# Expert units of the first gated MLP carried across the borders of the attention loop

## The diff under test

Every body now runs 48 slots. The list is read one unit further on: slot 0 is the first step of a body's second unit, the last six slots are the first unit of the next body together with the down products of the body's own last unit. The first unit of all is computed in the front (steps -6 to -1: its gate product before the routing's transposes back, its first hidden product in the middle of the routing on VectorE). The last body is a copy outside the loop, where the last six slots hold only what is left of the last unit. The split of a body's second weights moves from the first score tiles to the stretch of the key and query splits and transposes, and the split at the body's end is left out in the last body.

```diff
--- before.py
+++ after.py
@@ -102,8 +102,8 @@
 
 
 
-SLOTS = 50
-PLACES = dict(w1=0, w2=32, start=1, qkv=1, rope=4, split0=5, split1=3, qt=(2, 5, 7), p1=(1, 3, 5, 7, 9),
+SLOTS = 48
+PLACES = dict(w2=32, start=1, qkv=1, rope=4, split0=5, split1=3, qt=(2, 5, 7), p1=(1, 3, 5, 7, 9),
               p0=0, negm=2, nt=2, av=1, ot=1, ao=2, wo=1)
 
 
@@ -124,23 +124,28 @@
     experts(PLACES["rope"])
     body.append(("split", 0))
     experts(PLACES["split0"])
+    body.append(("w", 1))
     body.append(("split", 1))
     experts(PLACES["split1"])
+    body.append(("wl", 3))
     for g in range(HKV):
         body.append(("kt", g))
+    body.append(("wl", 4))
     for i in range(HQ // 2):
         body.append(("qt", i))
         if i in PLACES["qt"]:
             experts(1)
+        if i == 3:
+            body.append(("wl", 5))
     experts(PLACES["p0"])
     for n in range(len(P1)):
         body.append(("p1", n))
 
-        for j, at in ((1, PLACES["w1"]), (2, PLACES["w2"])):
-            if n == at:
-                body.append(("w", j))
-            if n in (at + 2, at + 5, at + 8):
-                body.append(("wl", 3 * j + (n - at - 2) // 3))
+        at = PLACES["w2"]
+        if n == at:
+            body.append(("w", 2))
+        if n in (at + 2, at + 5, at + 8):
+            body.append(("wl", 6 + (n - at - 2) // 3))
         if n % 11 in PLACES["p1"]:
             experts(1)
     body.append(("negm", 0))
@@ -433,12 +438,11 @@
 
         def issued_before_p2():
 
-            gates = ups = downs = 0
+            gates, ups, downs = 2, 2, 0
             for k in range(BEFORE_P2):
-                n, s = divmod(k, 6)
-                gates += s in (0, 3)
-                ups += s in (1, 4)
-                downs += s in (2, 5) and n > 0
+                gates += k % 6 in (0, 3)
+                ups += k % 6 in (1, 4)
+                downs += k % 6 in (2, 5)
             return gates, ups, downs
 
         def lend_bank(eng, b, n):
@@ -546,7 +550,7 @@
 
         def expert_step(i, k, who, eng, b, last=False):
 
-            n, s = divmod(k, 6 if i == 0 else 4)
+            n, s = divmod(k + 6, 6) if i == 0 else divmod(k, 4)
             if i == 1:
                 todo = {0: [("g", n + 2, 0), ("silu", n + 2)],
                         1: [("u", n + 2, 0), ("product", n + 2)],
@@ -554,9 +558,9 @@
                         3: [("down", n, 1), ("hi", n + 2), ("lo", n + 2), ("add", n, 0), ("add", n, 1)]}[s]
                 if last:
                     todo = [step for step in todo if step[1] < 8]
-            elif n == 8:
-                todo = {0: [("hi", 15), ("lo", 15), ("down", 7, 0)],
-                        1: [("down", 7, 1), ("add", 7, 0), ("add", 7, 1)]}[s]
+            elif n == 8 and last:
+                todo = {0: [("lo", 15)], 1: [], 2: [("down", 7, 0)], 3: [("add", 7, 0)], 4: [],
+                        5: [("down", 7, 1), ("add", 7, 1)]}[s]
             else:
                 todo = {0: [("g", n, 0), ("silu", 2 * n)],
                         1: [("u", n, 0), ("product", 2 * n)],
@@ -566,8 +570,6 @@
                         5: [("down", n - 1, 1), ("hi", 2 * n + 1), ("add", n - 1, 1)]}[s]
                 if s == 0 and n > 0:
                     todo = [("lo", 2 * n - 1)] + todo
-                if s == 5 and n == 7:
-                    todo.remove(("hi", 15))
             for what, a, *r in todo:
                 if a < 0:
                     continue
@@ -588,6 +590,7 @@
 
         STATS = (22, 25, 28)
         MOE_FIRST, MOE_STEPS = range(-8, 0), 4 * 8
+        FFN_FIRST = range(-6, 0)
 
         def bodies(eng):
 
@@ -704,7 +707,7 @@
             for b in range(B):
                 dve_low(eng, f, b)
 
-        def dve_route(eng, f, link):
+        def dve_route(eng, f, link, between=None):
 
             E, top = 7 + f, 3 - f
             cmp = gcmp if f == 0 else gcmq
@@ -734,6 +737,8 @@
             lower = tri_s[:, 0:E, 0:E].rearrange("p (o i) j -> p o i j", o=1).to_broadcast([P, T, E, E])
             eng.tensor_tensor(c0, other, mine, ALU.is_gt)
             link(eng.tensor_tensor(c1, other, mine, ALU.is_equal))
+            if between:
+                between()
             link(eng.tensor_tensor(c1, c1, lower, ALU.mult))
             link(eng.tensor_tensor(c0, c0, c1, ALU.add))
             link(eng.tensor_reduce(gsc[:, :, 0:E], c0, AX.X, ALU.add))
@@ -808,9 +813,8 @@
                 load_expert(sp, 0, b, 2)
                 place_negm(b)
             load_expert(sp, 0, B - 1, 1)
-            load_expert(sp, 0, B - 1, 2)
             place_negm(B - 1)
-            sp.wait_ge(XS[0]["split"], NE + 1)
+            sp.wait_ge(XS[0]["split"], NE)
             load_expert(sp, 1, 0, 0)
             sp.wait_ge(hm_ready, B)
             sp.dma_start(wq2[:, :], w_qkv2).then_inc(l2_in, 16)
@@ -864,13 +868,16 @@
             act.activation(gh[1][:, :, :], graw[:, 1], ACT.Copy).then_inc(gate1_set, 1)
             act_logits(act, 0)
             act_route(act, 0)
+            for k in FFN_FIRST:
+                expert_step(0, k, "act", act, 0)
             act.wait_ge(rstd_ready, B + 1)
-            with act.Fori(0, B) as b:
+            for b, last in bodies(act):
                 for name, k in BODY1:
                     if name == "x":
-                        expert_step(0, k, "act", act, b)
+                        expert_step(0, k, "act", act, b, last)
                     elif name == "w":
-                        split_weights("act", act, 0, b, k)
+                        if k == 1 or not last:
+                            split_weights("act", act, 0, b, k)
                     elif name == "qkv":
 
                         bank = wait_full(act, RING1, 0, b, (name, k))
@@ -1013,12 +1020,15 @@
             pool.wait_ge(gate1_set, 1)
             pool.tensor_tensor(gl[1][:, :, :], graw[:, 1], gh[1][:, :, :].bitcast(F32), ALU.subtract)\
                 .then_inc(gates_set, 1)
-            with pool.Fori(0, B) as b:
+            for k in FFN_FIRST:
+                expert_step(0, k, "pool", pool, 0)
+            for b, last in bodies(pool):
                 for name, k in BODY1:
                     if name == "x":
-                        expert_step(0, k, "pool", pool, b)
+                        expert_step(0, k, "pool", pool, b, last)
                     elif name == "wl":
-                        split_weights("pool", pool, 0, b, k // 3, k % 3)
+                        if k < 6 or not last:
+                            split_weights("pool", pool, 0, b, k // 3, k % 3)
                     elif name == "rope":
 
                         wait_done(pool, RING1, 0, b, ("qkv", NT - 1))
@@ -1121,12 +1131,14 @@
             dve_low(dve, 0, 2)
             dve_low(dve, 0, 3)
             dve.wait_ge(late_in, 80)
-            dve_route(dve, 0, link)
-            with dve.Fori(0, B) as b:
+            dve_route(dve, 0, link, lambda: expert_step(0, -5, "dve", dve, 0))
+            for k in FFN_FIRST[2:]:
+                expert_step(0, k, "dve", dve, 0)
+            for b, last in bodies(dve):
                 chain = Chain(dve, dve_body1, CHAIN1 * b)
                 for name, k in BODY1:
                     if name == "x":
-                        expert_step(0, k, "dve", dve, b)
+                        expert_step(0, k, "dve", dve, b, last)
                     elif name == "rope":
 
                         wait_done(dve, RING1, 0, b, ("qkv", NT - 1))
@@ -1206,7 +1218,7 @@
                     elif name == "norm":
                         dve.wait_ge(ssq_ready, NT * b + NT)
                         dve.tensor_scalar(ve2[:, :], ssq[:, :], 1.0 / D, EPS, ALU.mult, ALU.add).then_inc(ve2_ready, 1)
-                        dve.wait_ge(XS[0]["acc_done"], 16 * b + 18)
+                        dve.wait_ge(XS[0]["acc_done"], 16 * b + (18 if last else 16))
                         mine = acc[:, bass.ds(NT * b, NT), :]
                         chain(dve.tensor_tensor(mine, mine, x1[:, :, :], ALU.add))
                         dve.wait_ge(r2_ready, b + 1)
@@ -1318,15 +1330,18 @@
             pe.sem_inc(y_full, KEEP)
             pe.wait_ge(ident_in, 16)
             pe_front(pe, 0)
+            expert_step(0, FFN_FIRST[0], "pe", pe, 0)
             pe_logits_back(pe, 0)
+            for k in FFN_FIRST[1:]:
+                expert_step(0, k, "pe", pe, 0)
             pe.wait_ge(pool_set, 4)
             pe.wait_ge(weights_set, 1)
-            with pe.Fori(0, B) as b:
+            for b, last in bodies(pe):
                 for name, k in BODY1:
                     if name == "x":
                         if k == BEFORE_P2:
                             return_banks(pe, b)
-                        expert_step(0, k, "pe", pe, b)
+                        expert_step(0, k, "pe", pe, b, last)
                     elif name == "qkv":
                         if k == 0:
                             pe.wait_ge(xc_in, 32 * b + 32)
```

## The computation

```python
def _expert_ffn(x, w1, wg, w2):
    return jax.nn.silu(x @ w1) * (x @ wg) @ w2
...
xn = _layernorm(x, axis=-1)
x = x + _L0_attn_ref(xn, ...) + _L0_ffn_ref(xn, ...)
# _L0_ffn_ref: shared expert + 7 routed experts (top 3), D = H = 256
output = _expert_ffn(x, Ws1, Wsg, Ws2)
for e in range(NUM_ROUTED):
    w_e = jnp.sum(topk_probas * (topk_idxs == e), axis=-1)
    output = output + _expert_ffn(x, W1[e], Wg[e], W2[e]) * w_e[..., None]
```

## The kernel as it stood

| | before |
|---|---|
| median of 3 runs | 880.95 us (878.64 to 881.11) |
| profiled execution | 877.0 us |
| its span | 875.4 us |
| granted TensorE clock, mean | 0.977 |
| TensorE matmul busy | 783.5 us (90%) |
| VectorE busy | 553.7 us (63%) |
| ScalarE busy | 382.6 us (44%) |
| GpSimd busy | 371.2 us (42%) |
| TensorE share of the chain that ended last | 66% |

### One profiled run, no edit

How to read it: one execution, slowest core, us unless ns; L and a number is a source line. 1 busy time by engine, 2 the same in 40 slices (tenths; PEclk the granted TensorE clock), 3 DMA queues, 4 the chain that set the end, 5 groups by cost and what they waited for, 6 DMA issues and landing times.

```text
span 875.4 us, 16080 instructions
## 1 busy us (share of the span) xinstructions
PE 783.5 (90%) x5208; PEld 617.1 (70%) x5208; DVE 553.7 (63%) x1099; ACT 382.6 (44%) x686; POOL 371.2 (42%) x308
## 2 busy tenths in 40 slices
PE   3799989799989799989799989789999958999995
PEld 2578737688837687837687727568888846888885
DVE  7868814568814668804668814579768784755755
ACT  4352285362285351285351384343543424444442
POOL 6424332524342523332533432134544425856855
PEclk9999999999999999999999999899999987999998
DMA  6201010101010101010001000400010001101100
GB/s 225 85 1 37 2 40 1 50 1 37 1 39 1 50 1 37 1 39 1 2 1 37 3 19 1 168 19 19 18 36 18 1 1 48 51 24 72 48 24 24
DMA packets 12088, 28.08 MB, mean 32 GB/s; under 512 B 2112, under 2 KB 4736, under 8 KB 11776
## 3 DMA queue, kind: packets, MB, share of 16 engines
q1 hardware_dynamic: 10448, 24.29, 8.0%
q0 software_dynamic: 576, 2.10, 0.7%
q10 hardware_dynamic: 1008, 0.88, 0.3%
HBM read 16.57 MB, written 2.10 MB: 21 GB/s over the span
## 4 chain that ended last, share of the span: by engine, by line
PE 66%; issue 11%; DVE 10%; POOL 7%; ACT 2%; DMA 2%; SPq 1%; DVEq 0%; POOLq 0%; ACTq 0%
PE PS L421 40%; PE PS L1397 5%; PE PS L1366 4%; PE PS L1387 4%; PE PS L1497 3%; PE PS L1518 3%; PE PS L1364 2%; POOL hid_l L531 2%; PE PS L1351 1%; DVE xn L619 1%; DVE hid_t L525 1%; DVE st L608 1%; DMA qT<-negT 1%; DVE oTs L1186 1%; POOL rt L1027 1%
## 5 line engine op out<-in xcount | busy, mean ns | idle before, releaser
L531 POOL TENSOR_TENSOR hid_l<-hid_t,hid_h 128x512 fp32r<-128x512 f32 x96 | 132.3, 1378 | 284.2 <-ACT hid_h L518 283.9
L421 PE MATMUL PS<-xTh,Wh 128*128 128x512 f32 x384 | 165.4, 431 | 18.8 <-DVE hid_t L525 13.8
L421 PE MATMUL PS<-xTh,Wl 128*128 128x512 f32 x384 | 153.6, 400 | 0.0
L421 PE MATMUL PS<-xTl,Wh 128*128 128x512 f32 x384 | 153.1, 399 | 0.0
L518 ACT ACTIVATE hid_h<-hid_t 128x512 fp32r<-128x512 f32 x96 | 60.6, 632 | 175.3 <-DVE hid_t L525 140.0
L543 DVE SCALAR_TENSOR_TENSOR acc<-PS,comb,acc 128x256 f32<-128x256 f32 x256 | 108.8, 476 | 40.8 <-PE PS L421 37.1
L421 PE MATMUL PS<-Wh,hid_h 128*128 128x256 f32 x384 | 114.7, 299 | 8.3 <-POOL hid_l L531 8.2
L512 ACT ACTIVATE hid_t<-PS 128x512 f32<-128x512 f32 x96 | 57.1, 595 | 132.0 <-PE PS L421 131.9
L525 DVE TENSOR_TENSOR hid_t<-hid_t,PS 128x512 f32<-128x512 f32 x96 | 65.7, 684 | 76.8 <-PE PS L421 75.3
L1173 DVE TENSOR_REDUCE mx<-PS 128x1 f32<-128x384 f32 (+3 forms) x176 | 104.0, 634 | 8.6 <-PE PS L1366 8.3
L421 PE MATMUL PS<-Wl,hid_h 128*128 128x256 f32 x384 | 108.9, 283 | 0.0
(11 more groups left out here) (223 smaller groups left out, 1515.2 us busy)
## 6 DMA issues: line engine op xcount, KB each, us to landing
wraw<-w_ffn_dram SPq DMA_DIRECT2D x9, 768.0 KB, 4.3
wraw<-w_moe_dram SPq DMA_DIRECT2D x8, 384.0 KB, 3.2
acc<-x_dram SPq DMA_DIRECT2D x4, 512.0 KB, 7.2
xc_h<-xTh SPq DMA_DIRECT2D x4, 512.0 KB, 3.2
xc_l<-xTl SPq DMA_DIRECT2D x4, 512.0 KB, 3.8
traw<-w_tern_dram SPq DMA_DIRECT2D x1, 2048.0 KB, 9.2
xd_h<-xTh SPq DMA_DIRECT2D x4, 512.0 KB, 3.2
xd_l<-xTl SPq DMA_DIRECT2D x4, 512.0 KB, 3.8
```

The costliest lines, as they stand in the source:

```text
L421: ins = eng.matmul(psum, lhs, rhs, start=first and n == 0, stop=last and n == 3 * len(pairs) - 1)
L531: eng.tensor_tensor(hid_l[n % 2][m][:, :], hid_t[h % 2][:, :], hid_h[n % 2][m][:, :].bitcast(F32), ALU.subtract).then_inc(s["lo_done"], 1)
```

## On the chip

The edit saved 0.8% of the run time.

| | before | after |
|---|---|---|
| median of 8 runs | 880.65 us (876.51 to 883.10) | 871.99 us (868.86 to 875.08) |
| profiled execution | 877.0 us | 870.5 us |
| its span | 875.4 us | 868.9 us |
| TensorE matmul busy | 783.5 us | 781.9 us |

The ratio is 0.992 with a 95% interval of 0.9897 to 0.9943: faster by 0.8%, 8.7 us by the medians (5 to 9 us by the interval), where 14 us were forecast. From the pages of before (two rows) and after (three rows): groups of TensorE's products (busy, mean ns, and idle time ahead with what ended most of it).

What follows compares the result with a forecast made beforehand. TensorE was taken to bound the four bodies, with idle time to win at borders. Front +5.3, borders -13.5, last body -8 us sum to -16.2; 2 us allowed for the weight split leaves about -14: 867 us, range 861 to 874.

Steps and rivals of the forecast that it cites:

- The lag itself: At each border, down products fill the next body's wait for hid_t: 1.35 + 2.9 + 0.2, about 4.5 us, three borders 13.5 us.
- The end of the last body: Last body loses four products, drain and wait; hm's transposes begin earlier, but fewer fillers stand between output steps: 8 us less.
- The loop's 1.51 us stays: At a border TensorE loses 1.51 us as the loop turns; the change was to leave this loss as it is.
- The early stage: Start of each body: earlier weight split puts a ScalarE copy and three GpSimd subtractions beside the splits; 0.5 to 1 us a body.
- The two adds on VectorE: Two more VectorE adds, 0.87 us each, just ahead of the splits at a body's start; expected not to lengthen that stretch.
- The front: Before the first body: 5.6 us of up matmuls and about 1 us of waits, some 1.4 us returning; +5.3 us.
- The 5.6 us of products: Before the first body, 24 up matmuls at 0.23 us each are added on TensorE, 5.6 us.
- About 1 us of waits: Waits that come with the 24 up matmuls before the first body, sized at about 1 us.
- The 1.4 us that were to return: In the first body, TensorE's wait of 2.58 us at 39.83 goes, giving back some 1.4 us of the cost before it.
- The reduced clock: Behind the wait for hid_t at the old kernel's first border the granted clock is 0.94, priced at about 1.2 us more.
- The opposite case: VectorE's chain of rotary, splits and adds binds each body's start, 5 us longer in four bodies, near 885 us; slower: chance 0.04.

## Afterwards

### Why the prediction was right in its direction and too large in its size

A distance, below, is the time from the start of one body's query transposes to that of the next body's; "written out" means that the bodies stand one behind the other in the code, without a loop.

The kernel became 8.7 us faster by the medians, for the reason given: TensorE bounds these bodies, its work stays the same, and idle time at the borders and at the end of the last body goes. In one profiled execution of each, 6.5 us apart, the borders gave 7.3 us, the end of the last body 8.25 us, and the front cost 9.2 us.

The lag itself: forecast were about 4.5 us a border (1.35 us of waiting for hid_l and 24 down products of about 2.9 us alone, which go from the end of a body, and 0.2 us for which the prediction gives no source), with the start of the next body as long as before. This was right: with the bodies written out and ScalarE's copy of the second weights put behind the second split, they are 123.6 us apart, against 127.96 us in the old kernel written out (127.8 us without the one border of the three that has a lower clock), so 4.2 to 4.4 us. From the first product of a body to its query transposes it takes 27.3 us with the downs inside, against 27.0 us without. The downs do fit into the wait for hid_t that stood there, which falls from 2.5 to 0.5 us.

The end of the last body: forecast 8 us, measured 8.25 us. Its terms hold too: about 9.8 us of products, drain and wait went, less 2.2 us of new waits between the output steps; the end of the old loop, which the forecast did not have, gave 0.4 us (106.70 us to the transposes of hm with the old kernel written out, against 107.09 us).

"The loop's 1.51 us stays": this step failed. The changed kernel pauses twice at TensorE's turn, 0.66 and 1.54 us at the first and 0.78 and 1.58 us at the second. With TensorE's code alone written out (862.2 us in all) the pauses go and the distances fall from 129.6 and 128.1 us to 125.0 us; against the 124.8 us with all engines written out, a turn costs 3.3 us at full clock (up to 3.9 us in a variant), and 4.8 us where the granted clock fell behind it to 0.83. In the old kernel a turn cost 2.1 us. At the third border there is no turn any more, since the last body is a copy; writing out the last body of the old kernel alone gave 1.4 us there. That this border gave 4.8 us, near the 4.5 us forecast, is therefore luck: the turn that is left out covers what the weight copy, below, takes away. Together the turns took back about 2 us: old three times 2.1 us, new 4.8 and 3.3 us, and 0.3 us left at the third. Why the turn is dearer in the changed kernel is open. It no longer has TensorE's wait for hid_l, 1.35 us, shortly ahead of it, in which instructions could be brought in; that this is the reason was not tried.

The early stage: 0.5 to 1 us a body was allowed for the weight split moved there. Its copy alone cost 1.2 us: with ScalarE's copy of 1.48 us moved from ahead of the second split to behind it, the distance falls from 124.8 to 123.6 us on straight code. For four bodies that is 4.7 us instead of 2 us. The two adds on VectorE, which the prediction feared more, cost with all else that moved there no more than the 0.3 us between 27.3 and 27.0 us.

The front: forecast +5.3 us (its terms add up to 5.2 us), measured +9.2 us. The 5.6 us of products were right. "About 1 us of waits" was the mis-sized term: TensorE waits 1.7 us for the first silu behind the routing's exponential and 0.25 us for the first hidden product, and ScalarE, in order, stood at a copy whose product VectorE does only after the routing, so that the query, key and value tiles were evacuated about 2 us late. With that product put inside the routing the rotary part starts 1.5 us earlier. The 1.4 us that were to return in the first body's early stage were taken by the weight copy: from the start of the rotary part to the query transposes it is 21.8 us after, against 22.0 us before, and 20.65 us with the copy behind the second split.

Of the 14 us forecast, the two profiled executions lack 7.5 us. The front is 3.9 us of that (the copy in the first body among them), the turns about 2 us, and the copy at the three borders 3.5 us, of which 2 us had been allowed.

The reduced clock: the prediction priced it at 1.2 us at the first border of the old kernel, but has no such term in its sum. It was no gain to be had there, because the old stage waited for VectorE anyway: the distances at full clock, 130.0 and 129.9 us, are within 0.3 us of the one with the lower clock, 130.2 us. In the changed kernel, with most of the waiting gone, the distance with the fall is 1.5 us longer than the one without; in three more executions with the loop kept this difference was 0.7, 1.2 and 2.6 us.

The opposite case, 5 us more in each early stage, did not come; the whole of it is 1.5 us (28.5 us from a body's first product to its query transposes, against 27.0 us, both written out).

### What to carry to other kernels

When a pipeline is carried across a loop's border, the work that fills the gap is the easy part of the sum; ask next what else stood in that gap and will now be bare (the turn of the bounding engine's own code) and what each in-order engine must pass before it reaches the thing the border waits for. Here the bodies written out, one copy moved behind the split that others wait for, and one product moved into the routing took the changed kernel from 872.0 to 856.1 us, more than the change itself had given.

### What the runs showed of the hardware

A turn of a long loop on TensorE cost 2.1 to 4.8 us, part of it, in the changed kernel, in the middle of a product about 3 us behind the turn, and hardly any loop but TensorE's own counted: with its code written out and the other engines' loops kept, the time was 862.2 us, no longer than with all written out (863.9 us). In the 17 us around the first turn of the changed kernel (155 to 172 us) the profile shows four packets of an instruction queue, 0.07 MB in all; with the bodies written out it shows one in the same stretch. The Trainium skill, "Advanced Engine Details and Errata", section Control Flow Timing, gives about 51 ns for a branch and about 108 ns for one with a comparison; the turns measured here are over ten times that, so the branch alone is not what they cost. The same page, section ISA Cache, gives lines of 256 instructions, two of them in the usual 32 KB, and 128 KB on TensorE. A body has about 860 matmuls and as many weight loads; pauses that appear some matmuls into the turn and vanish in straight code would fit a loop that is longer than what the engine keeps, but no run here shows which instruction waited for which packet, nor how much TensorE keeps.

The clock of TensorE fell behind a turn in some executions and not in others: 0.83, 0.66 and 0.87 in stretches of 10 to 13 us, full in others. The pauses do not tell which: behind 1.00 and 1.75 us at one turn it stayed full, behind 0.66 and 1.54 us at another it fell. Nor does it take a turn: in the old kernel written out it was 0.82 for 9.4 us, behind a wait of 2.49 us for hid_t.

A table load on ScalarE took 1.28 us each time it appeared, as the Trainium skill, "ScalarE: Activation LUTs", section What ACT_TABLE_LOAD costs, says (about 1283 ns). The drain of about 1.38 us that the page adds to each switch does not show here: with the first silu put ahead of the exponential, that silu ends at 31.41 us, the table load begins at 31.42 us and the exponential at 32.72 us, 1.30 us later.
